# Row-shifted copies made inside SBUF instead of through DRAM, and a shorter lag of dwc's convolution

## The chip, the cores and the metric

One core of one Trainium2 chip runs the whole program. The metric is the device time of that core in microseconds (us); a kernel's time is the median of several executions. All data is float32, except in the last convolution.

## What is computed

Four layers in a row on x of shape 4 x 128 channels x 96 x 96. The change touches only the third, a block of attention with depthwise convolutions (each channel has its own nine weights of a 3 x 3 window):

```python
t = img2tok(x)
t = t + img2tok(_dwconv(tok2img(t), cpe1_w, cpe1_b))
shortcut = t
tn = _ln(t, n1_g, n1_b)
act_res = silu(tn @ actproj_w + actproj_b)
ti = tn @ inproj_w + inproj_b
ti = silu(img2tok(_dwconv(tok2img(ti), dwc_w, dwc_b)))
# _attn(ti): queries and keys from ti @ qk_w, values v = ti, linear attention,
#            plus lepe = _dwconv(v, lepe_w, lepe_b)
t = shortcut + _attn(ti) * act_res @ outproj_w + outproj_b
t = t + img2tok(_dwconv(tok2img(t), cpe2_w, cpe2_b))
t = t + mlp(_ln(t, n2_g, n2_b))
```

Before it stand a layer with two 1 x 1 products and a selective scan; behind it a 3 x 3 convolution with binary weights.

## The kernel before

**Tiling.** Channels lie on the 128 partitions, one image at a time in SBUF, in four large regions R[0] to R[3], either plain or with a frame of zeros (98 x 98). An image is worked in NB = 12 blocks of 8 rows (768 elements a partition). A loop over the 4 images holds all stages one behind the other. Within a stage `pipelined(engine, count, [(lag, step), ...])` writes out the order on one engine by hand: at time t it runs each step for block t - lag. Engines signal each other with one semaphore per result; `done(i, b)` is the value that says that block b of image i is done. A step writes its wait in front of its instruction, and an engine (and SyncE, which issues all DMAs) works strictly in that order.

**The stages that count here**, with the names used below:
- D, the end of the layer before, whose last step `residual` (L1406) gives the input of cpe1 in R[0] (signal d_out).
- cpe1: ScalarE computes the centre tap (L835), VectorE the left and right taps (L1432), TensorE the six taps of the rows above and below (`shifted_taps`, L985), VectorE adds (L1417, signal e1 t), then TensorE's products `centre` and `var` (L965), ScalarE's square, Ln, Exp (L824, L828, L830) and VectorE's normalise (L1422). The next `convolve` waits for e1 t of the block before, because all blocks use banks 0 and 1 of PSUM.
- dwc: TensorE's two products `in_act` (L965, weights m_w_in and m_w_act), evacuated by VectorE (`ti`, L1443, into R[3]) and ScalarE (L844), each of which the next `in_act` waits for; then the same three parts of a convolution, added at L1450, and ScalarE's silu (L848) into R[0].
- F1: keys, values and their sum; nothing of it is touched.
- F2: per block the products query, denominator, attend (two products in one, L1152 and L1153), project and the taps of lepe, in that order of `pipelined`: `[(0, query), (1, denominator), (2, attend), (3, project), (2, convolve)]`. GpSimd multiplies at L674, L675 and L680, VectorE at L1510, L1515, L1504 and L1432.

**The taps of rows -1 and +1 on TensorE.** `shifted_taps` is 24 matmuls a block: for each dw, for each of four channel quarters j, for each half s of the block's rows. A matmul contracts 64 partitions (32 channels of row -1 and the same 32 of row +1) into 32 output partitions, so it fills one eighth of the array: rows 64*half and on, columns 32*j and on. Here half = s, so that the eight (j, s) of one dw lie on eight different parts of the array. Each float32 matmul shows as two records, hence 48 records a block. For that the copies have to bring the 32 channels of each quarter, once shifted up and once down, onto the partitions of half s.

**The copies before.** A block of the image is stored from SBUF to a scratch tensor in DRAM (`store_x`, `store_ti`, `store_v`), and four DMAs read it back in the other layout (`fetch_shifted`, L512, two buffers by parity p). The load of block b waits for the stores of blocks b and b + 1 (L522) and for the convolution of block b - 2, which frees the buffer. In SyncE's order the load of block b stands directly behind the store of block b + 1. dwc's convolution has lag 6.

Of the kernel before, what the change touches and what calls it, by code (L numbers as in the profile page):

```python
# [15 lines left out]
F32 = mybir.dt.float32  # L16
# [3 lines left out]
ds = bass.ds  # L20

P = 128
CM = 64
ROWS = 8
# [53 lines left out]
def build(nc, t, out):  # L78
# [9 lines left out]
    QUARTER = BLK // 4  # L88
    GROUP = HALF * SP
    REP = 4 * GROUP  # L90

    scratch = {c: nc.dram_tensor("scratch_" + c, [P, SP * SP], F32).ap() for c in ("cpe1", "dwc", "lepe")}

# [13 lines left out]
    with ctx:  # L107
# [3 lines left out]
        def sem(name):  # L111
            return ctx.enter_context(nc.semaphore(name))
# [199 lines left out]
        f2_tab = [sem(f"f2_tab{n}") for n in range(2)]  # L312
        v_stored = sem("v_stored")
        x_stored = [sem(f"x_stored{n}") for n in range(2)]
        x_shifted = [sem(f"x_shifted{n}") for n in range(2)]
        ti_stored = [sem(f"ti_stored{n}") for n in range(2)]
        ti_shifted = [sem(f"ti_shifted{n}") for n in range(2)]
# [166 lines left out]
        def _(sp):  # L484
# [8 lines left out]
            with sp.Fori(0, B, 1) as i:  # L493
# [10 lines left out]

                def stored_rows(b):
                    return ds(ROWS * SP * b, (ROWS + 2 if isinstance(b, int) and b == NB - 1 else ROWS) * SP)

                def fetch_shifted(conv, b, p, landed_sem):

                    for q in range(4):  # L510
                        rows = scratch[conv][:, ds(ROWS * SP * b + 2 * SP * q, GROUP)]
                        sp.dma_start(shifted_rows(p)[32 * q:32 * q + 32, :].rearrange("c (j x) -> c j x", j=4),  # L512
                                     rows.rearrange("(j c) x -> c j x", j=4)).then_inc(landed_sem, 16)

                def rows_landed(stored, b, p):

                    if is_first(b):
                        sp.wait_ge(stored[p], landed(i, b, p))
                        sp.sem_inc(rows_seen, 1)
                    if not (isinstance(b, int) and b == NB - 1):  # L520
                        sp.wait_ge(stored[1 - p], landed(i, b + 1, 1 - p))
                        sp.sem_inc(rows_seen, 1)  # L522

                def store_x(b, p):
                    sp.wait_ge(d_out, done(i, b))
                    sp.dma_start(scratch["cpe1"][:, stored_rows(b)], R[0][:, stored_rows(b)]).then_inc(x_stored[p], 16)

                def load_x_shifted(b, p):
                    rows_landed(x_stored, b, p)
                    sp.wait_ge(e1["conv"], done(i, b - 2))  # L530
                    fetch_shifted("cpe1", b, p, x_shifted[p])

                def store_ti(b, p):
# [3 lines left out]
                    sp.wait_ge(e2_ti, done(i, b))  # L537
                    sp.dma_start(scratch["dwc"][:, stored_rows(b)], R[3][:, stored_rows(b)]).then_inc(ti_stored[p], 16)

                def load_ti_shifted(b, p):  # L540
                    rows_landed(ti_stored, b, p)
                    if is_first(b):
                        sp.wait_ge(e1["conv"], done(i, NB - 1))
                        sp.sem_inc(rows_seen, 1)
                    sp.wait_ge(e2_conv, done(i, b - 2))
                    fetch_shifted("dwc", b, p, ti_shifted[p])

                def store_v(b, p):
                    sp.wait_ge(e2_v, done(i, b))
                    sp.dma_start(scratch["lepe"][:, stored_rows(b)], R[0][:, stored_rows(b)]).then_inc(v_stored, 16)  # L550

                def load_shifted(b, p):
                    if is_first(b):
                        sp.wait_ge(e2_conv, done(i, NB - 1))
                        sp.sem_inc(rows_seen, 1)
                    sp.wait_ge(f2_conv, done(i, b - 2))
                    if is_first(b):
                        sp.sem_inc(rows_seen, 1)
                        sp.wait_ge(v_stored, i * (16 * NB) + 16 * NB)
                    fetch_shifted("lepe", b, p, v_shifted[p])  # L560

# [131 lines left out]
        def _(a):  # L693
# [10 lines left out]
            with a.Fori(0, B, 1) as i:  # L704
# [234 lines left out]
        def _(pe):  # L939
# [38 lines left out]
            def shifted_taps(conv, bank, p, fresh):  # L978

                rows = shifted_rows(p).rearrange("p (j r w) -> p j r w", j=4, w=SP)  # L980
                for dw in range(3):
                    for j in range(4):
                        for s in range(2):
                            c0, half = P * dw + 32 * j, slice(CM * s, CM * s + CM)
                            last = pe.matmul(psum[32 * j:32 * j + 32, bank + s, 0:HC], shifted[conv][half, c0:c0 + 32],  # L985
                                             rows[half, j, :, dw:dw + S], start=(fresh and dw == 0), stop=(dw == 2))
                return last

            with pe.Fori(0, B, 1) as i:
# [68 lines left out]
                def convolve(b, p):  # L1058
                    pe.wait_ge(e1["t"], done(i, b - 1))
                    pe.wait_ge(x_shifted[p], i * (32 * NB) + (b * 32 + (64 - 32 * p)))  # L1060
                    pe.sem_inc(shift_begun, 1)
                    shifted_taps("cpe1", 0, p, True).then_inc(e1["conv"], 1)
# [20 lines left out]
                def dwc(b, p):  # L1083
                    pe.wait_ge(ti_shifted[p], i * (32 * NB) + (b * 32 + (64 - 32 * p)))
# [72 lines left out]
                def convolve(b, p):  # L1157

                    pe.wait_ge(v_shifted[p], i * (32 * NB) + (b * 32 + (64 - 32 * p)))
                    pe.sem_inc(shift_begun, 1)  # L1160
                    shifted_taps("lepe", 4, p, False).then_inc(f2_conv, 1)
# [58 lines left out]
        def _(v):  # L1220
# [76 lines left out]
            with v.Fori(0, B, 1) as i:  # L1297
# [343 lines left out]
```

## Time and profile before

| | us |
|---|---|
| median of 3 runs (4023.28 to 4030.32) | 4027.68 |
| the profiled execution, whole | 4027.62 |
| its span, first to last instruction | 4025.8 |
| TensorE busy | 3162.7 (79%) |
| VectorE busy | 2550.7 (63%) |
| ScalarE busy | 2292.1 (57%) |
| GpSimd busy | 1090.3 (27%) |
| DMA, all queues | 24.7% of 16 engines' span |
| mean granted clock of TensorE | 0.921 of full |

In the first image the stage cpe1 lies from 410 to 500 us, dwc from 500 to 605, F1 to 693 and F2 to 815; the other three images follow at distances of about 1000 us with the same pattern. Busy time is a union of records; TensorE's records of one block overlap each other, so a busy TensorE is not the same as a full one.

### The profile page before, as it was taken

To read this page: it belongs to the slowest core of one execution; us is meant where nothing else is said; L and a number is where in the kernel's file an instruction comes from. 1 tells how busy PE (TensorE), PEld (TensorE's weight loads), DVE (VectorE), ACT (ScalarE), POOL (GpSimd) and SP (SyncE) were. 2 spreads that over 40 slices of the span, in tenths; PEclk is the share of its full clock that TensorE was granted. 3 is DMA by queue.
4 is the path that set the end of the run, shared out by engine and by line. 5 is a ranking of instruction groups with operands and counts; after the bars stand their busy time and mean duration, and the time that the engine had idled before them with its cause. 6 is when DMAs were issued, how large, how long until landed. Compare 5 with 4: busy or idle time off the path is not lost. (4 is left out here: it accounts for less than half of the span.)

```text
span 4025.8 us, 51117 instructions
## 1 busy us (share of the span) xinstructions
PE 3162.7 (79%) x15966; PEld 1723.0 (43%) x15966; DVE 2550.7 (63%) x2659; ACT 2292.1 (57%) x2589; POOL 1090.3 (27%) x612
## 2 busy tenths in 40 slices
PE   4778767969778876887976877687897687778699
PEld 2344326435434433644543433353454343345355
DVE  4777547874377744787447864578736696457861
ACT  2788434467478743446747863344765786334385
POOL 0235002631023500363102440036210353004520
PEclk9899988989889998998988999898998899989899
DMA  2001463500200146350020024634002002464301
GB/s 62 16 0 32 113 159 121 151 1 0 84 11 0 32 117 186 107 135 0 8 84 3 0 55 118 182 109 113 0 28 68 0 0 76 114 175 126 87 0 48
DMA packets 137441, 274.41 MB, mean 68 GB/s; under 512 B 17443, under 2 KB 93862, under 8 KB 137254
## 3 DMA queue, kind: packets, MB, share of 16 engines
q1 hardware_dynamic: 137254, 272.04, 24.4%
q8 instruction: 102, 1.67, 0.2%
q14 instruction: 85, 0.70, 0.1%
HBM read 194.10 MB, written 77.88 MB: 68 GB/s over the span
## 5 line engine op out<-in xcount | busy, mean ns | idle before, releaser
L1432 DVE SCALAR_TENSOR_TENSOR work<-region,cols,work 128x768 f32<-128x768 f32 x288 | 391.8, 1360 | 15.2 <-DVE work L1432 8.8
L648 POOL TENSOR_TENSOR region<-region 128x768 f32<-128x768 f32 x96 | 210.9, 2201 | 371.0 <-ACT region L817 365.3
L965 PE MATMUL psum<-region,m_fc 128*128 128x384 f32 (+1 forms) x768 | 282.8, 491 | 10.9 <-ACT work L917 10.9
L611 POOL TENSOR_TENSOR work<-work 128x768 f32<-128x768 f32 x48 | 114.9, 2398 | 621.6 <-ACT work L737 531.0
L1194 PE MATMUL psum<-work,m_fc 128*128 128x384 f32 x768 | 282.6, 491 | 0.0
L965 PE MATMUL psum<-region,m_cen 128*128 128x384 f32 (+1 forms) x384 | 164.6, 555 | 137.8 <-DVE region L1544 62.1
L622 POOL TENSOR_TENSOR work<-work,region 128x768 f32<-128x768 f32 x96 | 174.2, 1815 | 237.8 <-DVE work L1366 237.8
L217 DVE SCALAR_TENSOR_TENSOR region<-region,cols 128x768 f32<-128x768 f32 x192 | 223.8, 1165 | 17.5 <-POOL region L648 9.5
L965 PE MATMUL psum<-work,m_avg 128*128 128x384 f32 x576 | 222.2, 510 | 15.9 <-ACT work L779 7.9
L662 POOL COPY region<-work 128x768 f32<-128x768 f32 x4 | 3.3, 825 | 814.6 <-DVE work L1473 814.6
L1351 DVE SCALAR_TENSOR_TENSOR work<-region,cols,work 128x768 f32<-128x768 f32 x144 | 202.2, 1430 | 34.0 <-POOL work L611 18.3
L917 ACT ACTIVATE work<-psum,cols 128x768 f32<-128x768 f32 x192 | 172.8, 900 | 88.4 <-PE psum L965 85.5
L985 PE MATMUL psum<-work,m_dwc_shifted 64*32 64x384 f32 x2304 | 147.3, 655 | 90.1 <-DMA work<-scratch_dwc 89.9
L965 PEld LDWEIGHTS psum<-region,m_fc 128*128 128x128 f32 x768 | 144.1, 192 | 121.4 <-ACT work L917 43.5
L1194 PEld LDWEIGHTS psum<-work,m_fc 128*128 128x128 f32 x768 | 142.1, 190 | 111.5 <-DVE region L1548 21.2
L965 PE MATMUL psum<-region,m_w_dt 128*128 128x384 f32 (+1 forms) x384 | 150.1, 520 | 35.6 <-DVE work L1366 25.3
L965 PE MATMUL psum<-region,m_ph_a 128*128 128x384 f32 x192 | 97.0, 592 | 97.2 <-DVE region L1317 58.0
L965 PEld LDWEIGHTS psum<-region,m_cen 128*128 128x128 f32 x384 | 71.3, 207 | 233.5 <-DVE region L1538 108.8
L881 ACT ACTIVATE region<-psum,cols 128x768 f32<-128x768 f32 x48 | 43.2, 900 | 221.5 <-PE psum L965 221.4
L965 PE MATMUL psum<-region,m_dwl 128*128 128x384 f32 (+1 forms) x192 | 92.1, 564 | 97.7 <-DVE work L1351 97.7
L985 PE MATMUL psum<-work,m_cpe_shifted 64*32 64x384 f32 x2304 | 111.7, 514 | 69.1 <-DMA work<-scratch_cpe 51.3
L1379 DVE TENSOR_TENSOR_SCAN work<-work,psum 128x768 f32<-128x768 f32 x88 | 159.6, 1814 | 3.1
(242 smaller groups left out, 7782.2 us busy)
## 6 DMA issues: line engine op xcount, KB each, us to landing
work<-scratch_cpe SPq DMA_DIRECT2D x192, 196.0 KB, 3.8
work<-scratch_dwc SPq DMA_DIRECT2D x192, 196.0 KB, 3.7
work<-scratch_lepe SPq DMA_DIRECT2D x192, 196.0 KB, 3.9
region<-in_tab_ch SPq DMA_DIRECT2D x48, 768.0 KB, 5.3
region<-in_x SPq DMA_DIRECT2D x48, 384.0 KB, 3.2
region<-in_tab_tok SPq DMA_DIRECT2D x48, 384.0 KB, 3.1
out<-work SPq DMA_DIRECT2D x48, 384.0 KB, 2.3
scratch_cpe<-region SPq DMA_DIRECT2D x44, 392.0 KB, 4.6
```

The costliest lines, as they stand in the source:

```text
L217: eng.scalar_tensor_tensor(out=tgt, in0=prow(k, b, *TAPS[n]), scalar=tap_weight(conv, TAPS[n]), in1=tgt, op0=ALU.mult, op1=ALU.add).then_i ...
L611: g.tensor_tensor(tile(4 + p), tile(p), tile(2 + p), ALU.add).then_inc(b_taps[0], 1)
L622: g.tensor_tensor(tile(2 + p), tile(p), flat(2, sweep_block(sweep, b)), ALU.mult)\
L648: g.tensor_tensor(chain_tile(conv, n, p), chain_tile(conv, n - 1, p), chain_tile(conv, n, p), ALU.add).then_inc(tap_done[n], 1)
L881: a.activation(halves(region_tile(3, 8 + p)), pair(0), ACT.Relu, scale=-1.0, bias=col("q_nb"))\
L917: a.activation(halves(tile(4 + j)), pair(0), ACT.Gelu, bias=col("fc1_o", j)).then_inc(g_gelu, 1)
L965: last = pe.matmul(psum[:, bank + s, 0:HC], weights[:, :], moving(s), start=(n == 0), stop=(n == len(terms) - 1))
L985: last = pe.matmul(psum[32 * j:32 * j + 32, bank + s, 0:HC], shifted[conv][half, c0:c0 + 32], rows[half, j, :, dw:dw + S], start=(fresh an ...
L1194: last = pe.matmul(psum[:, 4 + s, 0:HC], fc2[:, P * j:P * (j + 1)], static(tile(4 + j))(s), start=(j == 0), stop=(j == 3))
L1351: v.scalar_tensor_tensor(out=by_row(tile(6 + p)) if n == 4 else sofar, in0=prow(3, b, *scan_tap(n)), scalar=col("l1taps", n), in1=sofar, o ...
L1379: v.tensor_tensor_scan(way(tile(6 + p)), way(tile(4 + p)), way(bu_flat), initial=start, op0=ALU.mult, op1=ALU.add).then_inc(c["h"], 1)
L1432: v.scalar_tensor_tensor(out=by_row(tile(acc + p)), in0=prow(k, b, *TAPS[n]), scalar=tap_weight(conv, TAPS[n]), in1=by_row(tile(acc + p)), ...
```

## The change

1. The scratch tensors and all stores to them are gone. `fetch_shifted` copies straight from the region in SBUF to the buffer, with 8 DMAs a block of 32 partitions each (98 KB a piece) in place of 4 of 196 KB. Such a copy can't split channels over the free dimension, so the layout changes: partitions 64*half to 64*half + 63 now hold the channel quarters 2*half and 2*half + 1, one behind the other in the free dimension (`odd`), with all 8 rows of the block.
2. The loads wait for the compute signal of the next block (d_out, e2_ti, e2_v) instead of a store's landing.
3. `shifted_taps` follows the layout: quarter j reads half = j // 2 of the partitions, for both halves s of the block's rows. There are still 24 matmuls a block of the same shape, now on four different parts of the array, in two turns.
4. dwc's convolution, its side taps and its sum lag 3 blocks instead of 6, its centre tap 2 instead of 5, silu_v 4 instead of 7.

```diff
-    GROUP = HALF * SP
-    REP = 4 * GROUP
-    scratch = {c: nc.dram_tensor("scratch_" + c, [P, SP * SP], F32).ap() for c in ("cpe1", "dwc", "lepe")}
+    REP = 2 * ROWS * SP
...
-                def fetch_shifted(conv, b, p, landed_sem):
-
-                    for q in range(4):
-                        rows = scratch[conv][:, ds(ROWS * SP * b + 2 * SP * q, GROUP)]
-                        sp.dma_start(shifted_rows(p)[32 * q:32 * q + 32, :].rearrange("c (j x) -> c j x", j=4),
-                                     rows.rearrange("(j c) x -> c j x", j=4)).then_inc(landed_sem, 16)
...
+                def fetch_shifted(k, b, p, landed_sem):
+
+                    for odd in range(2):
+                        for half in range(2):
+                            for down in range(2):
+                                c0, to = CM * half + 32 * odd, CM * half + 32 * down
+                                sp.dma_start(shifted_rows(p)[to:to + 32, ROWS * SP * odd:ROWS * SP * (odd + 1)],
+                                             R[k][c0:c0 + 32, ds(ROWS * SP * b + 2 * SP * down, ROWS * SP)])\
+                                    .then_inc(landed_sem, 16)
 
                 def load_x_shifted(b, p):
-                    rows_landed(x_stored, b, p)
+                    sp.wait_ge(d_out, done(i, following(b)))
+                    sp.sem_inc(rows_seen, 1)
                     sp.wait_ge(e1["conv"], done(i, b - 2))
-                    fetch_shifted("cpe1", b, p, x_shifted[p])
+                    fetch_shifted(0, b, p, x_shifted[p])
...
-                pipelined(sp, NB, [(2, load_x_shifted), (0, store_x)])
-                pipelined(sp, NB, [(2, load_ti_shifted), (0, store_ti)])
-                pipelined(sp, NB, [(0, store_v)])
+                pipelined(sp, NB, [(0, load_x_shifted)])
+                pipelined(sp, NB, [(0, load_ti_shifted)])
...
-                pipelined(a, NB, [(0, silu_act), (5, dwc_centre), (7, silu_v)])
+                pipelined(a, NB, [(0, silu_act), (2, dwc_centre), (4, silu_v)])
...
-                rows = shifted_rows(p).rearrange("p (j r w) -> p j r w", j=4, w=SP)
+                rows = shifted_rows(p).rearrange("p (e r w) -> p e r w", e=2, w=SP)
                 for dw in range(3):
-                    for j in range(4):
-                        for s in range(2):
-                            c0, half = P * dw + 32 * j, slice(CM * s, CM * s + CM)
+                    for turn in range(2):
+                        for j in (0, 2, 1, 3):
+                            c0, half, s = P * dw + 32 * j, slice(CM * (j // 2), CM * (j // 2) + CM), turn ^ (j // 2)
                             last = pe.matmul(psum[32 * j:32 * j + 32, bank + s, 0:HC], shifted[conv][half, c0:c0 + 32],
-                                             rows[half, j, :, dw:dw + S], start=(fresh and dw == 0), stop=(dw == 2))
+                                             rows[half, j % 2, HALF * s:HALF * (s + 1), dw:dw + S],
+                                             start=(fresh and dw == 0), stop=(dw == 2))
...
-                pipelined(pe, NB, [(0, in_act), (6, dwc)])
+                pipelined(pe, NB, [(0, in_act), (3, dwc)])
...
-                pipelined(v, NB, [(6, left), (6, right), (0, ti), (6, add_taps)])
+                pipelined(v, NB, [(3, left), (3, right), (0, ti), (3, add_taps)])
```

`load_ti_shifted` and `load_shifted` change in the same way as `load_x_shifted`, with the signals e2_ti and e2_v of the following block.

## Rows read from the trace of the kernel before

**Rows 1.** The page's busy times (us, share of the span, records).
```profile
PE 3162.7 (79%) x15966; PEld 1723.0 (43%) x15966; DVE 2550.7 (63%) x2659; ACT 2292.1 (57%) x2589; POOL 1090.3 (27%) x612
```

**Rows 2.** Waits of SyncE's queue, whole run: line, waited for, us, times, longest.
```profile
SPq L522 <- DMA scratch_cpe<-region: 170.4, 44, 5.3
SPq L522 <- DMA scratch_dwc<-region: 168.8, 44, 4.9
```

**Rows 3.** Windows in cpe1, dwc, F2: length, busy PE PEld DVE ACT POOL, clock, DMA.
```profile
418.70:476.10 57.40, 41.32 (x452) 19.66 (x454) 30.97 (x33) 27.92 (x34) 0.00 (x0) 0.97 0.67 169
547.50:597.70 50.20, 28.73 (x356) 10.96 (x357) 21.84 (x23) 13.71 (x16) 0.00 (x0) 0.73 0.66 168
715.60:803.00 87.40, 84.57 (x677) 42.46 (x684) 77.24 (x68) 36.44 (x43) 60.79 (x30) 1.00 0.60 159
```

**Rows 4.** Timeline of one block of cpe1: start, length, engine, instruction, idle before.
```profile
454.87 2.17 PE L985 MATMUL psum<-work,m_cpe_shifted 64*32 64x384 f32 x48 [2.12 <-DMA work<-scratch_cpe]
456.03 1.82 SPq L512 DMA_DIRECT2D work<-scratch_cpe  x4
456.97 1.56 PE L965 MATMUL psum<-region,m_cen 128*128 x4
...
458.16 0.37 SPq L526 DMA_DIRECT2D scratch_cpe<-region  x1
...
461.80 2.17 PE L985 MATMUL psum<-work,m_cpe_shifted 64*32 64x384 f32 x48 [1.97 <-DMA work<-scratch_cpe]
```

**Rows 5.** Timeline of an early block of dwc: the rounds of one convolution.
```profile
530.19 2.17 PE L985 MATMUL psum<-work,m_dwc_shifted 64*32 64x384 f32 x48
...
535.06 0.18 PEld L985 LDWEIGHTS psum<-work,m_dwc_shifted 64*32 64x32 f32 x16 [0.55 <-issue]
535.06 2.17 PE L985 MATMUL psum<-work,m_dwc_shifted 64*32 64x384 f32 x48
...
535.41 0.15 PEld L985 LDWEIGHTS psum<-work,m_dwc_shifted 64*32 64x32 f32 x8 [0.17 <-issue]
...
536.38 0.15 PEld L985 LDWEIGHTS psum<-work,m_dwc_shifted 64*32 64x32 f32 x8 [0.17 <-issue]
...
537.15 0.94 PEld L965 LDWEIGHTS psum<-region,m_w_in 128*128 128x128 f32 x4 [0.62 <-issue]
```

**Rows 6.** Timeline of F2, one block in the middle.
```profile
750.64 2.17 PE L985 MATMUL psum<-work,m_lepe_shifted 64*32 64x384 f32 x48
...
755.12 2.54 POOL L680 TENSOR_TENSOR work<-work,region 128x768 f32<-128x768 f32 x1
...
759.51 2.17 PE L985 MATMUL psum<-work,m_lepe_shifted 64*32 64x384 f32 x48
```

**Rows 7.** Timeline of cpe1, its first and last convolution and the product behind it.
```profile
410.18 2.17 PE L985 MATMUL psum<-work,m_cpe_shifted 64*32 64x384 f32 x48
...
480.96 2.17 PE L985 MATMUL psum<-work,m_cpe_shifted 64*32 64x384 f32 x48
...
483.97 1.53 PE L965 MATMUL psum<-region,m_cen 128*128 128x384 f32 x4 [0.85 <-DVE region L1422]
```

**Rows 8.** The page's DMA issues: KB each, median us from issue to landing.
```profile
work<-scratch_cpe SPq DMA_DIRECT2D x192, 196.0 KB, 3.8
...
scratch_cpe<-region SPq DMA_DIRECT2D x44, 392.0 KB, 4.6
```

**Rows 9.** Timeline of the start of dwc: evacuation of block 1, products of 2 and 3.
```profile
510.50 1.02 DVE L1443 TENSOR_SCALAR region<-psum,cols 128x768 f32<-128x768 f32 x1 [5.91 <-PE psum L965]
511.57 1.56 PE L965 MATMUL psum<-region,m_w_in 128*128 128x384 f32 x4 [1.11 <-DVE region L1443]
...
515.53 1.56 PE L965 MATMUL psum<-region,m_w_in 128*128 128x384 f32 x4 [1.11 <-DVE region L1443]
```

**Rows 10.** Timeline of the end of dwc: the last two convolutions (merged) and the last sum.
```profile
597.67 6.05 PE L985 MATMUL psum<-work,m_dwc_shifted 64*32 64x384 f32 x96 [2.75 <-DMA work<-scratch_dwc]
...
604.51 0.95 DVE L1450 TENSOR_TENSOR work<-work,psum 128x768 f32<-128x768 f32 x1
```

More of the change, by code:

```diff
@@ L312, in build @@
         f2_tab = [sem(f"f2_tab{n}") for n in range(2)]
-        v_stored = sem("v_stored")
-        x_stored = [sem(f"x_stored{n}") for n in range(2)]
         x_shifted = [sem(f"x_shifted{n}") for n in range(2)]
-        ti_stored = [sem(f"ti_stored{n}") for n in range(2)]
         ti_shifted = [sem(f"ti_shifted{n}") for n in range(2)]
@@ L503, in load_tok_table, with load_ti_shifted @@
                         .then_inc(f1_tab[p], 16)
-                def stored_rows(b):
-                    return ds(ROWS * SP * b, (ROWS + 2 if isinstance(b, int) and b == NB - 1 else ROWS) * SP)
-                def fetch_shifted(conv, b, p, landed_sem):
-                    for q in range(4):
-                        rows = scratch[conv][:, ds(ROWS * SP * b + 2 * SP * q, GROUP)]
-                        sp.dma_start(shifted_rows(p)[32 * q:32 * q + 32, :].rearrange("c (j x) -> c j x", j=4),
-                                     rows.rearrange("(j c) x -> c j x", j=4)).then_inc(landed_sem, 16)
[L515 to L526, printed above, removed]
+                def fetch_shifted(k, b, p, landed_sem):
[6 more added lines that the diff above has]
+                                    .then_inc(landed_sem, 16)
                 def load_x_shifted(b, p):
-                    rows_landed(x_stored, b, p)
+                    sp.wait_ge(d_out, done(i, following(b)))
+                    sp.sem_inc(rows_seen, 1)
                     sp.wait_ge(e1["conv"], done(i, b - 2))
-                    fetch_shifted("cpe1", b, p, x_shifted[p])
-                def store_ti(b, p):
+                    fetch_shifted(0, b, p, x_shifted[p])
+                def load_ti_shifted(b, p):
                     if is_first(b):
@@ L536, in store_ti @@
                         sp.sem_inc(rows_seen, 1)
[L537 to L542, printed above, removed]
                         sp.wait_ge(e1["conv"], done(i, NB - 1))
                         sp.sem_inc(rows_seen, 1)
+                    sp.wait_ge(e2_ti, done(i, following(b)))
+                    sp.sem_inc(rows_seen, 1)
                     sp.wait_ge(e2_conv, done(i, b - 2))
[L546 to L550, printed above, removed]
+                    fetch_shifted(3, b, p, ti_shifted[p])
                 def load_shifted(b, p):
@@ L555, in load_shifted @@
                         sp.sem_inc(rows_seen, 1)
+                    sp.wait_ge(e2_v, done(i, following(b)))
+                    sp.sem_inc(rows_seen, 1)
                     sp.wait_ge(f2_conv, done(i, b - 2))
[L557 to L560, printed above, removed]
+                    fetch_shifted(0, b, p, v_shifted[p])
                 def load_ch_table(b, p):
@@ L1059, in convolve @@
                     pe.wait_ge(e1["t"], done(i, b - 1))
-                    pe.wait_ge(x_shifted[p], i * (32 * NB) + (b * 32 + (64 - 32 * p)))
+                    pe.wait_ge(x_shifted[p], i * (64 * NB) + (b * 64 + (128 - 64 * p)))
                     pe.sem_inc(shift_begun, 1)
@@ L1083, in dwc @@
                 def dwc(b, p):
-                    pe.wait_ge(ti_shifted[p], i * (32 * NB) + (b * 32 + (64 - 32 * p)))
+                    pe.wait_ge(ti_shifted[p], i * (64 * NB) + (b * 64 + (128 - 64 * p)))
                     pe.wait_ge(e2_sum, done(i, b - 2))
@@ L1157, in convolve @@
                 def convolve(b, p):
-                    pe.wait_ge(v_shifted[p], i * (32 * NB) + (b * 32 + (64 - 32 * p)))
+                    pe.wait_ge(v_shifted[p], i * (64 * NB) + (b * 64 + (128 - 64 * p)))
                     pe.sem_inc(shift_begun, 1)
```

## The prediction, made before the changed kernel was run

> **What bounds the kernel now.** I read the page's busy times first: TensorE leads with 79% [rows 1], but that is an average over stages, so the next view is the windows by stage [rows 3]. The three stages with shifted copies differ. In F2 TensorE is busy for 84.57 of 87.40 us at full clock: that stage is bound by TensorE. In cpe1 it is busy for 41.32 of 57.40 us, in dwc for 28.73 of 50.20 us at a clock of 0.73: something else sets the pace. SyncE's waits name it: 88 waits for a store to scratch to land, 3.9 us each on average [rows 2]. One block in the timeline shows the ring [rows 4]: four loads are issued in 1.82 us, then the store of the next block in 0.37 us, then SyncE waits for that store to land before it may issue the next loads. Median landing is 4.6 us [rows 8], and 1.82 + 0.37 + 4.6 = 6.8; the distance of two convolutions is 461.80 - 454.87 = 6.93 us. TensorE sits idle for 1.97 to 2.12 us a block there, released by the DMA.
>
> **Part 1, the ring through DRAM goes.** In cpe1 and dwc the next bound is TensorE or the new copies. TensorE's own pace with convolution and two products is in early dwc, before the ring bites: 535.06 - 530.19 = 4.87 us a block [rows 5]. cpe1 has the same mix, so 4.87 there too.
>
> **Part 2, the convolution on four parts of the array.** The edit that isn't named in the change's description is the one that costs. In one convolution the weight loads come as 16 at once, then groups of 8: the first at 535.41, the fourth at 536.38, so one each 0.323 us [rows 5]. That is six rounds of eight, 48 records, and a round is as long as one record of a full 128x128 product: four of those take 1.56 us [rows 9], 4 x 0.323 and 0.27 of ends. Eight records run side by side because the eight (j, s) lie on eight parts of the array; the two records of one matmul and the next dw on the same part come one behind the other. The convolution holds TensorE for 537.15 - 535.06 = 2.09 us, six rounds of 0.323 and 0.15 of ends. After the change the same 48 records lie on four parts, 12 on each: twelve rounds, 12 x 0.323 + 0.15 = 4.03 us. Each convolution costs 1.94 us more at full clock. There are 3 x 12 x 4 = 144 of them. The bounds: no less than 12 rounds if a part of the array takes one record at a time, which all of the trace shows; up to zero extra if it doesn't (rival B).
>
> **F2.** Nothing was waiting for the copies here, so removing DRAM gives nothing. Distance of convolutions: 759.51 - 750.64 = 8.87 [rows 6], on average 87.40 / 10 = 8.74 [rows 3]. TensorE has at most 2.83 / 10 = 0.28 us of idle a block, and part of that may be waits on GpSimd, whose L680 ends at 757.66 just ahead of the product that needs it [rows 6]; a longer convolution hides those. So a block grows by 1.94 - 0.28 = 1.66 to 1.94; I take 1.85, since much of the 0.28 is the change between array shapes and missing records. VectorE (7.7 us a block) and GpSimd (6.1 us) [rows 3] stay below the new 10.6. All twelve convolutions are on the path, the last one too. 12 x 1.85 = **+22.2 us an image**.
>
> **The latency of the new copies, L.** From the end of convolution b - 2 to the landing of block b. Now, from the first issue at 456.03 to the convolution that waits for it at 461.80, it is 5.8 us with issues 0.455 apart [rows 4]. The eighth issue starts 7 x 0.455 = 3.2 us after the first. What follows the last issue now is 5.8 - 3 x 0.455 = 4.4 us with the same 784 KB in flight; with SBUF on both ends it may be shorter, and 3 us is less than the 3.8 us of any median load [rows 8]. So 6.2 to 7.6, and I take L = 7.0. The bytes are spread over 3.2 us of issues, so the last transfer waits less for those ahead of it. The upper bound, if copies between 32 partitions move at half the speed, is 3.2 + 2 x 4.4 = 12.
>
> The Trainium skill has a rule against this edit: in "SBUF — State Buffer", section on the DMA port swizzle, 32 partitions reach 8 of the 16 ports, and 0..31 is measured at 189 GB/s. By it 784 KB need 4.2 us, which is an estimate from that page, and L becomes about 7.6; the sum below would grow by 10 us, to about 4092. The trace can't rule it out: each load of now already writes only 32 partitions, and 784 KB of them land within 5.8 us of the first issue [rows 4], a rate of at least 135 GB/s, which the page's figure meets; copies that also read 32 partitions of SBUF stand nowhere in it.
>
> **cpe1 after.** A block takes TensorE 4.87 + 1.94 = 6.81 us. The copies allow (4.1 + L) / 2 = 5.6 us a block with two buffers, so they are covered until L = 9.5. The single PSUM pair allows 4.1 + 0.95 + 0.3 = 5.35, covered as well. First two distances 5.35 and 5.5 (no products yet, or one), then the copy of block 2 is 0.3 late, then nine of 6.81: 72.4 us from the first to the last convolution, against 480.96 - 410.18 = 70.8 [rows 7]. (Now the first and last distances are short because their copies were ready.) Behind the last one, the product at 483.97 came 3.0 us after the convolution's start, 0.85 of it idle, waiting for VectorE; now it comes 4.05 after. **+1.6 + 1.05 = +2.7 us an image.** The gain of removing the ring is eaten by the rounds.
>
> **dwc after.** The evacuation of block 1 ends at 511.52 [rows 9]; the copies of block 0 are issued then (before, they waited for a store and for lag 6) and land at 518.6. TensorE's product of block 3 starts at 515.53 and leaves it free at 518.3 [rows 9]. So the first convolution starts at 518.6 instead of 530.19. Eight distances of 6.81 bring block 8 to 573.1. Blocks 9 to 11 have no products beside them; there the copies bind: block b starts 4.1 + 7.0 after block b - 2. Block 7 starts at 566.3, so block 9 at 577.4, 10 at 584.2, 11 at 588.5, end 592.6. Now the last convolution ends at 597.67 + 6.05 = 603.7 [rows 10]. **-11.1 us an image.** VectorE's order (left, right, ti, sum) fits: 4.1 us of work a block. The shorter lag itself takes 3 x 3.96 us off the fill [rows 9]; at the old lag the in_act products would run ahead without cover for the convolution. The removed store of v is behind dwc's path and the tables of F1 have been early enough; nothing for that.
>
> **The sum.** 22.2 + 2.7 - 11.1 = 13.8 an image, times 4 = +55 us. The profiled execution took 4027.6 us and stands at the median of the runs (4027.7). Forecast **4082 us**. The other images have the same distances within about 1 us a stage.
>
> **Rivals.**
> A, the forecast: twelve rounds, TensorE sets the pace in all three stages. For it: the groups of eight and the full product's record have one length. 76%.
> B, ends faster: the parts of the array are not what limits the rounds; the queue takes eight records at a time even on four parts, and a convolution stays at 2.1 us. Then F2 is unchanged, cpe1 runs at 4.87 (first two distances 4.3: 52.4 instead of 70.8, -18.4), dwc starts at 518.6, runs at 4.87, its last three bound by 2.2 + 7.0 a pair, and ends at 572.9, -30.8. Together -49 an image, -197: 3831 us. Against it: if one part could take two records at once, a full product's four records would not need 1.3 us. The point from which the change pays is a convolution under 3.6 us, since of each us more F2 alone pays 12 an image and the other two stages about 21. 9%, with values between.
> C, the copies bind: L over 9.5. With L = 12, cpe1 and dwc go at (4.1 + 12) / 2 = 8.05 a block; cpe1 +14, dwc starts 5 later and ends 24 later than in A; +38 an image, 4234 us. Against it: bytes a block fall by a third, from 1176 to 784 KB, where the DMA share was 0.67 [rows 3]. 12%, most of it with L of 9.5 to 11 and times up to 4150.
> D, the change does not bring lag 3 a gain: the first copies of dwc come late and the fill is as now; +10 an image, 4120. 3%.
>
> **Range.** Within A: F2's 1.66 to 1.94 is -9 to +4 us in all; L from 6.2 to 9.5 is -13 to +45; TensorE's clock at the stage ends (0.73 in dwc now, and a denser stage may keep it at full into F1) is -12 to +4. So 4048 to 4130, and I extend the top to 4135 for the lower part of C. What a measurement here can tell from no change is about 0.2%, 8 us. Faster 0.10, same 0.03, slower 0.87.
>
> **What the profile after would show.** The convolution as 48 records in about 4.1 us, weights in groups of 4 each 0.32 us, against 2.17 and groups of 8 if B. F2's distance 10.6, against 8.8. cpe1's 6.8 with TensorE busy over 95% and at full clock; a wait of `convolve` for a DMA in mid-stage would be C, and then the first issue to the convolution shows L. dwc's first convolution 18 us after the stage's first product. TensorE's busy time up by some 250 us while the span grows by 55. I am wrong if the records of one part overlap, or if eight small copies take more than 9.5 us.

## The result and the profile after

The changed kernel takes **4080.3 us** (median of 4 runs, 4079.75 to 4080.77), the kernel before on the same chip 4025.48 us (4 runs, 4021.1 to 4030.32). The ratio is 1.0138, 95% interval [1.0123, 1.0153]: 55 us slower. The forecast was 4082 us and +55. The profiled execution of after took 4079.97 us with a span of 4078.2 and a mean clock of 0.937 of full (0.921 before).

The page of after: busy times, traffic to DRAM, and the new copies (KB each, median us to landing). They answer to [rows 1] and [rows 8].

```profile
PE 3379.9 (83%) x15966; PEld 1800.9 (44%) x15966; DVE 2521.0 (62%) x2659; ACT 2290.9 (56%) x2589; POOL 1088.8 (27%) x612
...
HBM read 78.49 MB, written 18.87 MB: 24 GB/s over the span
...
work<-region SPq DMA_DIRECT2D x1152, 98.0 KB, 2.1
```

Traffic to DRAM fell from 272 MB (194.10 read and 77.88 written on the page of before) to 97 MB, and TensorE works 217 us longer for the same 15966 records. Next, the windows by stage (the columns of [rows 3]): cpe1, dwc without its last blocks, F2.

```profile
418.70:476.10 57.40, 57.03 (x475) 24.21 (x477) 32.17 (x35) 28.64 (x34) 0.00 (x0) 1.00 0.53 124
526.00:575.00 49.00, 49.00 (x404) 20.41 (x406) 28.31 (x31) 18.44 (x22) 0.00 (x0) 1.00 0.52 121
715.60:803.00 87.40, 87.40 (x570) 41.55 (x572) 59.04 (x59) 33.15 (x39) 50.10 (x25) 1.00 0.54 149
```

TensorE is busy without a gap in dwc and F2 and for 57.03 of 57.40 us in cpe1, at full clock. Against [rows 3] the idle time of cpe1 (16 us) and of dwc (21 us) is gone, and the same 87.40 us of F2 hold 570 records of TensorE in place of 677. Then the timeline of one block in cpe1, weight loads (PEld) among it:

```profile
452.61 9.31 SPq L506 DMA_DIRECT2D work<-region  x12
...
453.81 0.15 PEld L958 LDWEIGHTS psum<-work,m_cpe_shifted 64*32 64x32 f32 x8 [0.55 <-issue]
453.81 4.08 PE L958 MATMUL psum<-work,m_cpe_shifted 64*32 64x384 f32 x48
454.17 0.12 PEld L958 LDWEIGHTS psum<-work,m_cpe_shifted 64*32 64x32 f32 x4 [0.20 <-issue]
454.49 0.13 PEld L958 LDWEIGHTS psum<-work,m_cpe_shifted 64*32 64x32 f32 x4 [0.20 <-issue]
...
457.82 1.56 PE L938 MATMUL psum<-region,m_cen 128*128 x4
...
459.22 1.45 PE L938 MATMUL psum<-work,m_avg 128*128 128x384 f32 x4
...
460.60 0.15 PEld L958 LDWEIGHTS psum<-work,m_cpe_shifted 64*32 64x32 f32 x8 [0.55 <-issue]
```

The convolution is 48 records in 4.08 us; its weights go in groups of four, one group each 0.32 us (454.17, 454.49), where before it was groups of eight at the same distance [rows 5]. The distance of two convolutions is 460.60 - 453.81 = 6.79 us.

The stages, in us per image, mean of the four, from the timeline of TensorE: cpe1 from the start of its first convolution to the start of dwc's first product, dwc from there to the start of F1's first, F2 from the start of its first product to the end of its last.

| | before | after | predicted change | measured change |
|---|---|---|---|---|
| cpe1 | 89.2 | 92.2 | +2.7 | +3.0 |
| dwc | 108.7 | 99.1 | -11.1 | -9.6 |
| F2 | 126.2 | 146.8 | +22.2 | +20.6 |
| all three, times 4 | | | +55 | +56 |

What lies outside the three stages changed by -4 us in all, so the span grew by 52.4 us.

### The profile page after: what moved, and what is told of

Same layout as the page of the kernel before. It is cut to its first block and busy times, and to the rows that moved or that the text cites. A ratio compares the mean times of both kernels' runs of the same rounds, so it can differ in the third digit from the quotient of the medians.

```text
span 4078.2 us, 51713 instructions
## 1 busy us (share of the span) xinstructions
PE 3379.9 (83%) x15966; PEld 1800.9 (44%) x15966; DVE 2521.0 (62%) x2659; ACT 2290.9 (56%) x2589; POOL 1088.8 (27%) x612
## 5 line engine op out<-in xcount | busy, mean ns | idle before, releaser
L1406 DVE SCALAR_TENSOR_TENSOR work<-region,cols,work 128x768 f32<-128x768 f32 x288 | 358.4, 1244 | 16.2 <-DVE work L1406 10.0
L1325 DVE SCALAR_TENSOR_TENSOR work<-region,cols,work 128x768 f32<-128x768 f32 x144 | 202.2, 1430 | 34.0 <-POOL work L584 18.4
L958 PE MATMUL psum<-work,m_dwc_shifted 64*32 64x384 f32 x2304 | 198.9, 490 | 15.5 <-DMA work<-region 14.2
L958 PE MATMUL psum<-work,m_cpe_shifted 64*32 64x384 f32 x2304 | 195.6, 484 | 6.5 <-DVE region L1391 5.0
L958 PE MATMUL psum<-work,m_lepe_shifted 64*32 64x384 f32 x2304 | 195.6, 484 | 0.0
L1168 PEld LDWEIGHTS psum<-work,m_fc 128*128 128x128 f32 x768 | 142.1, 190 | 111.5 <-DVE region L1522 21.2
```

Of the source, the lines that this page charges most:

```text
L1168: last = pe.matmul(psum[:, 4 + s, 0:HC], fc2[:, P * j:P * (j + 1)], static(tile(4 + j))(s), start=(j == 0), stop=(j == 3))
L1325: v.scalar_tensor_tensor(out=by_row(tile(6 + p)) if n == 4 else sofar, in0=prow(3, b, *scan_tap(n)), scalar=col("l1taps", n), in1=sofar, o ...
L1406: v.scalar_tensor_tensor(out=by_row(tile(acc + p)), in0=prow(k, b, *TAPS[n]), scalar=tap_weight(conv, TAPS[n]), in1=by_row(tile(acc + p)), ...
```

## Experiments

Two theories of mine stood before the first runs. **R (rounds)**: four parts of the array take 12 rounds where eight take six, whatever feeds them, and this is what costs. Its rival: the time comes from the new copies. For what the ring through DRAM had cost: **O (order)**, it is SyncE's order of stores and loads, against the rival that DRAM and its latency themselves are too slow.

### Half the matmuls on four parts

```diff
-                for dw in range(3):
-                    for turn in range(2):
+                for dw in range(2):
+                    for turn in range(2 - dw):
...
```

Three of the six turns are left out, so the result lacks some of the taps.

> The changed kernel with half of the matmuls of shifted_taps left out: dw 0 in both turns and dw 1 in one, so that a convolution is six rounds on four parts of the array and some taps are missing from the result. Theory (the cost of the change is the number of rounds on one part): a convolution falls from 4.08 to 2.15 us, F2 goes back by 81 us in all to its time before the change, cpe1 runs at 4.9 us a block and dwc too, together 3837 us (3820 to 3860). Rival (the copies or something else of the change sets the pace, not the rounds): the convolution gets shorter, but cpe1, dwc and F2 keep their distances of 6.8 and 10.7 us, over 4040 us.

Measured: 3922.9 us (3920.6 to 3924.9), ratio to before 0.9756 [0.974, 0.9772]. The rival's "above 4040" falls: the rounds are what made the change slow. But theory R's 3837 was missed by 86 us, for a reason that stood nowhere in the prediction. F2 came back to before's pace (8.8 us a block). dwc did not reach TensorE's own 4.87 us. SyncE's queue and TensorE in dwc of this kernel:

```profile
503.20 57.05 SPq L506 DMA_DIRECT2D work<-region  x78
```

```profile
528.71 2.14 PE L958 MATMUL psum<-work,m_dwc_shifted 64*32 64x384 f32 x24 [2.18 <-DMA work<-region]
530.78 1.56 PE L938 MATMUL psum<-region,m_w_in 128*128 x4
532.17 1.45 PE L938 MATMUL psum<-region,m_w_act 128*128 x4
534.35 2.14 PE L958 MATMUL psum<-work,m_dwc_shifted 64*32 64x384 f32 x24 [0.72 <-DMA work<-region]
...
540.29 2.14 PE L958 MATMUL psum<-work,m_dwc_shifted 64*32 64x384 f32 x24 [1.02 <-DMA work<-region]
```

TensorE waits for a DMA in each block, and the queue is one run: 78 issues in 57.05 us, 0.73 each. A row of the timeline bridges short gaps, so it alone doesn't show that the queue is full; but the list of SyncE's waits from 510 to 577 us is empty, and no gap between two issues there is over 0.8 us. One copy holds SyncE for 0.53 us and the next follows 0.66 us after the start of the last; eight, and 0.45 us on average between blocks, make 5.75 us, and the distance measured is (540.29 - 528.71) / 2 = 5.79. That gave a new theory Q, tested below.

### Twice the matmuls on eight parts

```diff
-                for dw in range(3):
+                for n in range(6):
+                    dw = n // 2
...
-                                             rows[half, j, :, dw:dw + S], start=(fresh and dw == 0), stop=(dw == 2))
+                                             rows[half, j, :, dw:dw + S], start=(fresh and n == 0), stop=(n == 5))
```

> The kernel before with every matmul of shifted_taps issued twice (the result has these taps doubled): copies through DRAM and eight parts of the array as before, but twelve rounds. Theory (rounds): a convolution takes 4.08 us, F2 grows by 81 us in all; cpe1 and dwc, which the ring of stores and loads holds at 7 us, grow by some 3 and 4 us an image, the last convolutions being longer: 4135 us (4115 to 4155). Rival (F2 grew in the changed kernel through the copies inside SBUF, by contention with VectorE and GpSimd): F2 does not grow, under 4070 us.

Measured: 4151.7 us, ratio 1.0324 [1.0307, 1.0342]. As theory R says, and without any new copy in the kernel. Two rows of TensorE in F2:

```profile
715.48 4.11 PE L986 MATMUL psum<-work,m_lepe_shifted 64*32 64x384 f32 x96
...
726.17 4.10 PE L986 MATMUL psum<-work,m_lepe_shifted 64*32 64x384 f32 x96
```

96 records on eight parts take 4.11 us, 48 records on four parts 4.08 us (above), and 48 on eight 2.17 us [rows 6]. F2 takes 147.7 us an image here and 146.8 in after. So twelve rounds alone account for the whole of F2's loss.

### F2 alone back to DRAM and eight parts

The change stays in cpe1 and dwc; in F2 the store, the four loads of `fetch_shifted` and the loop over eight parts of the kernel before come back:

```diff
+                pipelined(sp, NB, [(0, store_v)])
...
-                    shifted_taps("lepe", 4, p, False)
+                    stored_taps("lepe", 4, p, False)
```

> The changed kernel with F2 alone undone: v is stored to DRAM and read back, and lepe's taps lie on eight parts in six rounds; cpe1 and dwc as in the changed kernel. Theory: F2's share of the change is +81 us and nothing else hangs on it, so 3999 us (3990 to 4008), faster than both kernels by 0.6% and more. Rival: the twelve stores of v in front of F1's tables and the traffic of DRAM cost what they did not before, 4010 us or more.

Measured: 3983.8 us (3980.3 to 3989.1), ratio 0.9907 [0.989, 0.9923]. It beats both kernels. F2 is back to 125.9 us an image, 4 x 20.9 = 84 us less than in after. The expectation of 3990 to 4008 was missed all the same: some 9 us more come from the joint between two images (from the last product with m_fc to the next image's first with m_ph_a), which in its three places is 44.2 us here and 47.3 in before and after. Three of the kernels below have the short joint too, without an edit near it, the others have 46.7 to 47.1; what causes it is open.

### The old lag with the new copies

```diff
-                pipelined(a, NB, [(0, silu_act), (2, dwc_centre), (4, silu_v)])
+                pipelined(a, NB, [(0, silu_act), (5, dwc_centre), (7, silu_v)])
...
-                pipelined(pe, NB, [(0, in_act), (3, dwc)])
+                pipelined(pe, NB, [(0, in_act), (6, dwc)])
...
```

> The changed kernel with dwc's lags back at 6, 5 and 7. Theory: the first convolution of dwc comes 11.9 us later, five distances with the products beside them stay at 6.8, and six without them are bound by the copies at 5.7 instead of three: the stage grows by 9 us an image, 4117 us (4105 to 4125). Rival (the lag alone does nothing, since TensorE has the same work in the stage and the products that run ahead are not lost): within 5 us of 4080.

Measured: 4123.3 us, ratio 1.0253 [1.0236, 1.027], the interval clear of after's. dwc takes 111.2 us an image against 99.1; 11.8 of the 12.1 lie before the first convolution, where three more blocks of products run at the pace of two evacuations:

```profile
518.84 1.56 PE L938 MATMUL psum<-region,m_w_in 128*128 128x384 f32 x4 [1.11 <-DVE region L1417]
...
522.80 1.56 PE L938 MATMUL psum<-region,m_w_in 128*128 128x384 f32 x4 [1.11 <-DVE region L1417]
```

3 x 3.96 = 11.9. So the shorter lag is worth 12 us an image, more than the 9.6 that dwc gained: with the old lag dwc takes 111.2 us against 108.7 before, so the new copies gained nothing there once the longer convolution was paid.

### The ring loosened, DRAM kept

Before, with the loads four blocks behind the stores in SyncE's order (two before), nothing else:

```diff
-                pipelined(sp, NB, [(2, load_x_shifted), (0, store_x)])
-                pipelined(sp, NB, [(2, load_ti_shifted), (0, store_ti)])
+                in_order(4, load_x_shifted, store_x)
+                in_order(4, load_ti_shifted, store_ti)
```

(`in_order` is `pipelined` unrolled over the blocks, and the stores signal four semaphores in turn.)

> The kernel before, copies through DRAM on eight parts, with one thing changed: in SyncE's order the loads of block b stand four blocks behind the stores instead of two, so that the store they wait for was issued long before. Theory (the ring was the order of the queue, not the way through DRAM): SyncE no longer waits for stores; a block of cpe1 and of dwc goes towards TensorE's 4.9 us, cpe1 shrinks by some 16 us an image and dwc by 15: 3900 us (3880 to 3930). First rival (the DMA engines): their share was 0.67 at 7 us a block, which would be 0.96 at 4.9; the distance stays above 5.4 us and the time above 3930. Second rival (the latency through DRAM itself bounds): no change, 4025.

Measured: 3916.6 us (3914 to 3920), ratio 0.9738 [0.9716, 0.9761], as theory O says. SyncE's waits for a store, 339 us in all before [rows 2], are gone from its list. TensorE in early dwc and in cpe1 of this kernel, two stretches of one timeline:

```profile
446.94 2.17 PE L988 MATMUL psum<-work,m_cpe_shifted 64*32 64x384 f32 x48
450.22 1.53 PE L968 MATMUL psum<-region,m_cen 128*128 x4 [1.11 <-DVE region L1425]
...
452.98 2.17 PE L988 MATMUL psum<-work,m_cpe_shifted 64*32 64x384 f32 x48
456.23 1.53 PE L968 MATMUL psum<-region,m_cen 128*128 x4 [1.08 <-DVE region L1425]
...
528.57 2.17 PE L988 MATMUL psum<-work,m_dwc_shifted 64*32 64x384 f32 x48
530.66 1.56 PE L968 MATMUL psum<-region,m_w_in 128*128 x4
532.05 1.45 PE L968 MATMUL psum<-region,m_w_act 128*128 x4
533.44 1.84 PE L988 MATMUL psum<-work,m_dwc_shifted 64*32 64x384 f32 x40
```

dwc runs at 533.44 - 528.57 = 4.87 us a block, TensorE's own pace, with everything still going through DRAM. cpe1 stands at 6.04: TensorE waits 1.1 us a block for VectorE's normalise (L1425 here), behind ScalarE's Exp. So cpe1 has a floor of 6.0 us of its own, below which a shorter convolution did not bring it; my 4.87 for cpe1, in rival B, was wrong.

### The same with dwc's lag at four

```diff
-                in_order(4, load_ti_shifted, store_ti)
+                in_order(3, load_ti_shifted, store_ti)
...
-                pipelined(pe, NB, [(0, in_act), (6, dwc)])
+                pipelined(pe, NB, [(0, in_act), (4, dwc)])
...
```

> As loads_later, and dwc's convolution lags 4 blocks with its loads 3 behind the stores. Theory: the first convolution of dwc comes two products (7.9 us) earlier, and the end of the stage moves by most of it: 20 to 30 us less than loads_later. Rival: with store and load on the way the copy of block b comes too late for lag 4, and the stage runs at the pace of the copies: no gain or a loss against loads_later.

Measured: 3890.0 us (3883 to 3894), ratio 0.9664 [0.9639, 0.9688], the fastest whole kernel here: 132 us ahead of before (4022.0 on that chip) and some 188 ahead of after (1.0138 x 4022 = 4077). The window over dwc's blocks 0 to 6 (columns as above):

```profile
511.00:545.00 34.00, 33.80 (x393) 15.75 (x392) 26.03 (x28) 17.13 (x20) 0.00 (x0) 1.00 0.98 255
```

TensorE is busy for 33.80 of 34.00 us, and the DMA engines for 0.98 of the time: in this stretch both have next to nothing left.

### Theory Q: SyncE's issues bind

Q: the eight copies hold SyncE for 5.75 us a block, and that is the pace of dwc wherever TensorE needs less. Its rival T: the transfers themselves, or a pair of buffers with their latency. Four kernels test it (before: 4022.69 us on that chip). The first gives half of dwc's copies to ScalarE's queue, in the kernel with half the matmuls; the last does so in the whole kernel after:

```diff
+                def load_ti_down(b, p):
...
+                    for odd in range(2):
+                        for half in range(2):
+                            c0, to = CM * half + 32 * odd, CM * half + 32
+                            a.dma_start(shifted_rows(p)[to:to + 32, ROWS * SP * odd:ROWS * SP * (odd + 1)],
+                                        R[3][c0:c0 + 32, ds(ROWS * SP * b + 2 * SP, ROWS * SP)])\
+                                .then_inc(ti_shifted[p], 16)
...
-                pipelined(a, NB, [(0, silu_act), (2, dwc_centre), (4, silu_v)])
+                pipelined(a, NB, [(2, load_ti_down), (0, silu_act), (2, dwc_centre), (4, silu_v)])
```

> The kernel after with half of the matmuls of shifted_taps left out (six rounds on four parts, as in six_rounds_4), and in dwc the four copies of the lower row of each block are issued by ScalarE's queue instead of SyncE's. Theory Q (in six_rounds_4 dwc is paced by SyncE, which issues eight copies at 0.66 us each and 0.45 us of waits = 5.75 us a block, back to back): issuing is halved, TensorE binds dwc at 4.87 us a block as in early dwc of before. Block 0 to 8 goes from 47.1 to about 39.5 us, the last three blocks from 21.2 to about 16; 12.7 us an image less, 3922.9 - 51 = 3872 (3855 to 3885). Theory T (the transfers themselves, or the latency of a pair of buffers, bind at 5.75 us for 784 KB): the same bytes go over the same buffers, so dwc keeps 5.75 us a block and the time 3923 (3913 to 3930).

> The kernel after, whole, with the four copies of the lower row of each dwc block issued by ScalarE's queue. With twelve rounds TensorE binds dwc at 6.8 us a block up to block 8, so only blocks 9 to 11 can gain. Theory Q (their distances of 5.4, 5.8 and 5.7 us are eight issues of SyncE): they go to about 4.5 us, 3.6 us an image less: on a chip where before takes 4021 and after 4077, 4063 (4055 to 4070). Theory T (they are 4.1 + 7.0 us a pair of buffers, whatever issues them): 4077 (4072 to 4082).

Measured: 3867.4 us (3864.7 to 3870.5), ratio 0.9617 [0.9597, 0.9636], for the first. Blocks 0 to 8 of dwc take 38.8 us instead of 47.1, the last three 13.3 instead of 21.2. TensorE's rows no longer name the DMA:

```profile
530.05 2.14 PE L972 MATMUL psum<-work,m_dwc_shifted 64*32 64x384 f32 x24
532.12 1.56 PE L952 MATMUL psum<-region,m_w_in 128*128 x4
533.51 1.45 PE L952 MATMUL psum<-region,m_w_act 128*128 x4
534.90 2.14 PE L972 MATMUL psum<-work,m_dwc_shifted 64*32 64x384 f32 x24
```

4.85 us a block with the same bytes, the same buffers and the same copies. SyncE's queue now has a gap of 2.3 us in each block. For dwc with the short convolution T falls and Q holds. Of the 56 us by the ratios some 7 are the short joint; dwc itself fell from 92.1 to 76.5 us an image. For the whole kernel: 4055.7 us (4055.2 to 4056.7), ratio 1.0083 [1.0064, 1.0103]; after on this chip would be at 1.0138 x 4022.7 = 4078, so 22 us less. dwc's end is 3.2 us an image shorter, 13 us; the other 9 are the 3 us between images again. These three blocks were not bound by the queue alone, as Q has it; what bound them is told below, with dwc.

The Trainium skill has both halves of this. "Perfetto Trace Analysis", section "Optimizing DMA Performance", names a DMA sequencer whose track is solid slices as a bound of its own, and that window as descriptor generation; the 57.05 us row above, with no wait in it, agrees. "DMA: Bandwidth & Descriptors", section "Issuing engines are not separate DMA queues", says that a second issuing engine saves only the sequencer's time, usually small beside the transfer; here the sequencer's time was the pace of a stage, and the second engine took 15.6 us an image off it.

Is the price one per copy, per partition or per byte? The same bytes in half as many copies:

```diff
-                            for down in range(2):
-                                c0, to = CM * half + 32 * odd, CM * half + 32 * down
-                                sp.dma_start(shifted_rows(p)[to:to + 32, ROWS * SP * odd:ROWS * SP * (odd + 1)],
-                                             R[k][c0:c0 + 32, ds(ROWS * SP * b + 2 * SP * down, ROWS * SP)])\
+                            c0 = CM * half
+                            sp.dma_start(shifted_rows(p)[c0:c0 + 64, ROWS * SP * odd:ROWS * SP * (odd + 1)],
+                                         R[k][c0:c0 + 64, ds(ROWS * SP * b + 2 * SP * odd, ROWS * SP)])\
...
```

> As six_rounds_4, but each block is copied by four transfers of 64 partitions (196 KB) in place of eight of 32 partitions (98 KB), in all three stages: the same bytes, half the issues; the rows below are taken from the wrong channels, so that part of the computation is left out. Theory Q with a price per transfer: 0.53 us each stays, SyncE needs 3.1 us a block, dwc falls to TensorE's 4.87 us a block (-12.7 us an image), cpe1 stays near 6.0 us a block, which is its own chain of VectorE, TensorE and ScalarE in loads_later (-2 us an image), F2 does not change: 3864 (3845 to 3880). Theory Q with a price per partition or byte: an issue takes about 1.06 us, all stays at 3923. Theory T (transfers bind): 3923, with short issues and a longer wait of TensorE for the DMA.

and half the bytes in as many copies (`HALF * SP` in place of `ROWS * SP` elements on both sides):

> As six_rounds_4, but each of the eight copies brings only four of the eight rows (49 KB in place of 98 KB); the other rows of the block are left out of the computation. Theory Q with a price per transfer or per partition: issues stay at 0.53 us and dwc at 5.75 us a block; only the landing behind the last issue is shorter: 3915 (3905 to 3925). Theory Q with a price per byte, or theory T: dwc falls to 4.87 us a block as in the two kernels above, 3865 (3850 to 3880).

Measured: 3851.9 us (3847.2 to 3855.6), ratio 0.9578 [0.9557, 0.9599], for the 64 partitions; 3916.9 us (3914.5 to 3918.7), ratio 0.9736 [0.9717, 0.9755], for half the bytes. The pages' rows of the copies, first the 64 partitions:

```profile
work<-region SPq DMA_DIRECT2D x576, 196.0 KB, 3.2
```

then the half bytes, with SyncE's run in dwc:

```profile
work<-region SPq DMA_DIRECT2D x1152, 49.0 KB, 1.9
...
515.04 29.85 SPq L506 DMA_DIRECT2D work<-region  x41
```

41 issues in 29.85 us is 0.73 each, as with full size. So an issue has a price per copy: 0.53 us at 98 and at 49 KB, 0.51 at 196 KB and 64 partitions. Halving the bytes brought 6 us (8 by the ratios), halving the copies 71, of which some 7 are the short joint. In the former dwc stayed at 5.8 us a block, in the latter it ran at 4.85.

## Why the prediction was right, and where inside it wasn't

The mechanism of the forecast, twelve rounds with TensorE as the bound of all three stages, is what the runs show. That the sum came within 2 us of the time is in part luck: F2 was taken 1.6 us an image too high and dwc's gain 1.5 us too large, and the two cancel.

**The rounds: right.** Twelve rounds, 4.03 us predicted for what the convolution holds TensorE, 4.0 measured (453.81 to 457.82), groups of four at 0.32 us. TensorE's busy time rose by 217 us where some 250 were forecast. Both directions were shown: halving the rounds on four parts removes the loss, doubling them on eight parts makes it. Rival B (3831 us) was worked out with this; the run with six rounds gave 3923, since two floors stand between: cpe1's chain of 6.0 us and SyncE's 5.75 us a block. Had B come true, its time would have been wrong by 90 us. By their own rules B's dwc would end at 573.2 us, not at 572.9, and C's cpe1 would take 16 us more than A's, not 14; neither enters the forecast.

**F2: right, 1.6 us too high.** The distance went from 8.87 to 738.47 - 727.82 = 10.65 us, where 8.87 + 1.85 = 10.72 was forecast. What I left out are the last two distances: 8.9 and 7.8 us before, 9.4 and 9.3 after. There TensorE already waited for another engine in before, 1.64 us ahead of the last convolution; in after it is 1.23 us (last row below), so part of the longer convolution is hidden.

```profile
727.82 2.14 PE L958 MATMUL psum<-work,m_lepe_shifted 64*32 64x384 f32 x24
...
732.05 5.19 SPq L506 DMA_DIRECT2D work<-region  x8
...
738.47 0.15 PEld L958 LDWEIGHTS psum<-work,m_lepe_shifted 64*32 64x32 f32 x8 [0.55 <-issue]
...
806.43 0.88 PE L1126 MATMUL psum<-region,m_kv 128*128 128x384 f32 x2 [1.23 <-DVE work L1478]
```

**L, the latency of the copies: right in cpe1, by two errors that cancel.** I took 3.2 us for eight issues, 0.455 apart as for the loads from DRAM [rows 4], and 3.0 to 4.4 us behind the last. The second row above has eight issues in 5.19 us, so the last starts 4.6 us after the first; the median landing is 2.1 us. Together 6.7 to 6.9, against 7.0 taken. In cpe1 the first wait shows the sum:

```profile
412.80 8.51 SPq L506 DMA_DIRECT2D work<-region  x12
...
419.71 1.49 PE L958 MATMUL psum<-work,m_cpe_shifted 64*32 64x384 f32 x16 [0.28 <-DMA work<-region]
```

419.71 - 412.80 = 6.9 us, and 7.1 from the end of the convolution that frees the buffer. For a stage bound by TensorE only the sum counts, so the error didn't show. The split matters as soon as the copies bind: the landings of two buffers may overlap, the issues of one queue do not, and in the kernel with six rounds that was the pace.

**The port rule: left open.** The Trainium skill, "SBUF — State Buffer", section on the DMA port swizzle, was the source of the prediction's estimate of L = 7.6 and 4092 us. The time, 4080.3, lies nearer to the sum without the rule, but L itself was 7.1 in cpe1 and 7.1 to 8.1 in dwc's last blocks and doesn't decide. In no window did the traffic reach the page's 189 GB/s with these copies (121 to 124 GB/s in cpe1 and dwc above, 170 GB/s in dwc of the kernel with six rounds and two queues), so the rule was not put to the test. That 64 partitions landed in 3.2 us and 32 in 2.1 goes with twice the bytes as well as with anything else.

**cpe1: right.** 6.79 us a block against 6.81, 72.4 us from first to last convolution against 72.4, +3.0 us against +2.7. The pace came from adding 1.94 to dwc's 4.87, which for cpe1 was luck: its own chain needs 6.0 and stayed below 6.8.

**dwc: sign right, 1.5 us too much.** Two errors, seen in TensorE's timeline of the first image at the two ends of the stage, to be held against [rows 9] and [rows 10]; the last row is from the list of SyncE's waits from 560 to 592 us (us in all, times, longest):

```profile
507.67 2.86 PE L938 MATMUL psum<-region,m_w_in 128*128 128x384 f32 x4 [2.42 <-ACT region L817]
...
517.25 1.56 PE L938 MATMUL psum<-region,m_w_in 128*128 128x384 f32 x4 [1.11 <-DVE region L1417]
...
520.06 2.42 PE L958 MATMUL psum<-work,m_dwc_shifted 64*32 64x384 f32 x25
...
567.54 4.08 PE L958 MATMUL psum<-work,m_dwc_shifted 64*32 64x384 f32 x48
...
574.32 4.08 PE L958 MATMUL psum<-work,m_dwc_shifted 64*32 64x384 f32 x48
579.72 4.08 PE L958 MATMUL psum<-work,m_dwc_shifted 64*32 64x384 f32 x48 [1.33 <-DMA work<-region]
585.49 4.07 PE L958 MATMUL psum<-work,m_dwc_shifted 64*32 64x384 f32 x48 [1.69 <-DMA work<-region]
591.20 4.08 PE L958 MATMUL psum<-work,m_dwc_shifted 64*32 64x384 f32 x48 [1.63 <-DMA work<-region]
...
SPq L506 <- PE psum L958: 2.1, 2, 1.2
```

- The first convolution starts at 520.06, not 518.6. The stage's first products ran in larger part at the lower of the two clock levels: behind the same 2.9 us of idle the granted clock from 500.7 to 514 us was 0.74 of full, 0.87 before, and the products of block 3 start at 517.25 instead of 515.53. In the mean of the images little of this counts. I had worked from the first image of before, where the first convolution comes 29.5 us after the stage's first product; in the other three it comes after 31.1 to 31.2, in after always after 19.3.
- Blocks 9 to 11 have distances of 5.4, 5.8 and 5.7 us, 16.9 in all; I had 4.3, 6.8 and 4.3, 15.4 in all, from a pair of buffers in flight, 4.1 + 7.0. The step that failed is the size of L. The pair of buffers does bind: SyncE waits for a convolution of TensorE twice, before the copies of blocks 9 and 10. But from the end of convolution b - 2 (567.54 + 4.08 for block 9) to the start of convolution b it is 8.1, 7.1 and 7.4 us. Some 5.2 us of each are the eight issues in turn, 6.2 for block 9, where one issue took 1.56 us. With two queues the same three latencies are 6.6, 5.5 and 5.7 us; these blocks became 3.2 us shorter, and the rest of the stage stayed as it was.
- The eight distances between were 54.3 us in all, against 8 x 6.81 = 54.5.
- The lag's 3 x 3.96 us was right to 0.2 us, by the run with the old lag.

**What hid the gain.** The ring was worth removing: 339 us of SyncE's waits, and loosening it by the order of the queue alone gives 105 us. The change did remove it, and paid 144 convolutions of 1.9 us more for it, in three stages of which one had never waited for the ring.

## What to carry to other kernels

A layout is not neutral for TensorE: before a matmul is moved to another set of rows and columns, count on how many parts of the array its neighbours in the queue lie, since here matmuls of one part followed each other and only those of different parts ran together (four at a time or eight, each time 0.32 us). When a ring of stores and loads is bound by a landing, first look at what stands behind the waiting instruction in the queue; moving the loads two blocks later gave 105 us here with DRAM kept, while the copies inside SBUF, all issued by SyncE, gave 98 with half the matmuls left out and the shorter lag beside them. When one transfer is split into many, multiply the issue time of a copy between the same two memories by their number, and compare that with the block: it can be a bound of its own (5.75 us a block here), and a second issuing engine lifted it.

## What the runs showed of the hardware that I had not expected

- Issuing a copy from SBUF to SBUF holds SyncE for 0.53 us and lets the next start after 0.66 us, against 0.46 us a piece for the loads from DRAM (1.82 us for four, [rows 4]), although it moves half the bytes; ScalarE's queue mostly issues them in 0.54 to 0.79 us. The size (49, 98, 196 KB) made hardly a difference: 0.53, 0.53 and 0.51 us.
- The landing of such a copy is short: 1.9, 2.1 and 3.2 us for 49, 98 and 196 KB, against 3.8 us for 196 KB from DRAM [rows 8].
- 16 DMA engines busy for 0.98 of a stretch moved 255 GB/s of loads and stores through DRAM here, and TensorE still kept its own pace beside them.
